# Expert outputs kept in slot order, gathered by GpSimd where they are summed, and the expert stage unrolled

## The diff under test

Result rows stay in slot order: `slots_y` has the layout of `slots_x`, each pair of pages is written by one plain DMA of 256 KB, and the extra floats are gone. The slot numbers are kept for the whole kernel, and GpSimd gathers the four results of a tile with four indirect DMAs of 128 rows, in the retention and in the final sum. A token's slot number is rearranged so that one partition of a pair holds two neighbouring rows. The expert stage has no loop; the gate and up weights have three buffers instead of two, ScalarE copies the two down weights of a pair to partitions 0 to 63 and 64 to 127, and the down matmuls of the pair's two pages use these two halves of the rows and two PSUM banks. GpSimd has no work in the expert stage. In the route the normalised rows of all tiles are kept, so the second copy and the renumbering are left out; the slots are cleared once instead of twice.

```diff
 class Choices:
-    def load(self, sp, t):
...
-        sp.dma_start(self.ring[:, t % self.G], self.y[t]).then_inc(self.sem(f"in{t % self.G}"), 16)
+    def gather(self, pool, t):
         if t >= self.G:
+            pool.wait_ge(self.sem("added"), 2 * self.K * ((t - self.G) // 2 + 1))
+        for i in range(self.K):
+            pool.indirect_dma_start(out=self.ring[:, t % self.G, i, :], in_=self.k.slots.y, out_offset=None,
+                                    in_offset=bass.IndirectOffsetOnAxis(ap=self.k.slot[:, t, i:i + 1], axis=0))\
+                .then_inc(self.sem(f"in{t % self.G}"), 16)
...
 # experts, route stage, GpSimd
+                for j in range(BLK):
+                    t = BLK * n + j
+                    for i in range(K):
+                        pool.indirect_dma_start(out=slots.x, in_=xn[:, t, :], in_offset=None,
+                                                out_offset=bass.IndirectOffsetOnAxis(ap=slot[:, t, i:i + 1], axis=0))\
+                            .then_inc(sem(f"landed{n}"), 16)
...
 # experts, expert stage
+            def store(n):
+                sp.wait_ge(sem("y_kept"), n + 1)
+                sp.dma_start(y_v[n], ytile[:, n % YRING]).then_inc(sem(f"y_out{n % YRING}"), 16)
...
-        @block.gpsimd
-        def _(pool):
-            for n in range(NP):
-                pool.wait_ge(sem("numbers_kept"), n + 1)
-                pool.wait_ge(sem("y_read"), 2 + n + 1)
-                for j in range(2):
-                    pool.indirect_dma_start(
-                        out=slots.y, in_=ytile[:, n % YRING, j, :], in_offset=None, bounds_check=slots.pairs - 1,
...
+            def down(n):
+                pe.wait_ge(sem("ht_ready"), n + 1)
+                pe.wait_ge(sem("wd_ready"), n + 1)
+                if n >= 2:
+                    pe.wait_ge(sem("y_kept"), n - 1)
+                for j in range(2):
+                    rows = slice(j * F, (j + 1) * F)
+                    last = pe.matmul(y_ps[n % 2][:, j, 0:D], ht[rows, n % 2, j * P:(j + 1) * P],
+                                     wd_pair[rows, n % 2, :], start=True, stop=True)
+                last.then_inc(sem("y_full"), 1)
+
+            for s in range(NP + 3):
+                if s < NP:
+                    transposes(s)
+                if 1 <= s < NP + 1:
+                    hidden(s - 1)
+                if s >= 3:
+                    down(s - 3)
...
+            def stage_down(n):
...
+                for j in range(2):
+                    copied = act.activation(wd_pair[j * F:(j + 1) * F, n % 2, :],
+                                            wd[0:F, bass.ds(held[n][j], 1), :].rearrange("p o n -> p (o n)"), ACT.Copy)
...
+            def copy_weights(n):
+                if n % RING == 0:
+                    load_experts(mybir.EngineType.DVE, held, n)
+                if n >= 3:
+                    dve.wait_ge(sem("h_full"), n - 2)
+                for j in range(2):
+                    dve.tensor_copy(weights[:, n % 3, j],
...
 # final sum
+        @block.gpsimd
+        def _(pool):
+            for t in range(NT):
+                choices.gather(pool, t)
...
-            for t in range(NT):
-                choices.load(sp, t)
...
 # retention, GpSimd
+            for t in range(G):
+                choices.gather(pool, t)
             thirds = values.rearrange("p t g (s d) -> p (t g) s d", d=DH)
             pool.memset(thirds[:, :, 1, :], 0.0).then_inc(sem("values_cleared"), 1)
             pool.memset(blocks, 1.0).then_inc(sem("blocks"), 1)
...
-            for h in range(H):
-                layernorm_power(h)
+            choices.gather(pool, G)
+            choices.gather(pool, G + 1)
+            layernorm_power(0)
+            choices.gather(pool, G + 2)
+            choices.gather(pool, G + 3)
+            layernorm_power(1)
...
-            with pool.Fori(0, B - 1) as b:
+            for b in range(B - 1):
+                for t in range(6):
+                    choices.gather(pool, TB * (b + 1) + t)
                 layernorm_power(H * (b + 1))
+                for t in range(6, TB):
+                    choices.gather(pool, TB * (b + 1) + t)
                 layernorm_power(H * (b + 1) + 1)
```

More of the change, by code:

```diff
@@ L471, in experts @@
     arena.at = 0
[L472 to L477, removed]
+    TRING, LRING, HRING = 3, 3, SH + 2
+    xn = arena.take(NT, D)
+    XN_END = arena.at
     sgu = arena.take(KH, 2 * SH * P)
@@ L491, in experts @@
     wgu = arena.take(KH, E, 2 * F)
-    slot = arena.take(NT, K).bitcast(I32)
-    pair = arena.take(NT, K).bitcast(I32)
-    gate = k.gate
+    slot, gate = k.slot, k.gate
     expert_row = arena.take(NX).bitcast(I32)
@@ L506, in experts @@
     slot_f = arena.take(BLK * K)
+    row = arena.take(BLK * K).bitcast(I32)
+    within = arena.take(BLK * K).bitcast(I32)
+    odd = arena.take(BLK * K).bitcast(I32)
     gate_max = arena.take(NT)
@@ L523, in experts @@
     sg = arena.take(2, N)
-    HRING = SH + 2
     sht = arena.take(HRING, N)
     arena.at = at_experts
-    XRING, YRING = 8, 4
-    xin = arena.take(XRING, 2, W)
-    goes_to = arena.take(XRING, 2).bitcast(I32)
+    XRING, YRING, RING = 6, 4, 8
+    xin = arena.take(XRING, 2, D)
     xt = arena.take(2, 2 * KH * P)
-    weights = arena.take(2, 2, KH, 2 * F)
+    weights = arena.take(3, 2, KH, 2 * F)
     sig = arena.take(2, 2 * P)
     ht = arena.take(2, 2 * P)
+    wd_pair = arena.take(2, D)
     ytile = arena.take(YRING, 2, D)
@@ L540, in experts @@
     AHEAD = 2
-    LANDED = 16 * BLK * K // 2
+    LANDED = 16 * BLK * K
+    WD_LOADS = NB + 3
     with ExitStack() as ctx:
@@ L586, in _ @@
[L586 to L601, removed]
+            assert XN_END == NB * BLK * D and SGU_END % D == 0
+            scratch_end = -(-SCRATCH_END // D)
+            load_down(scratch_end, E)
+            for n in range(NB):
+                if n == NB - 3:
+                    sp.wait_ge(sem("tile_expert"), 1)
+                    sp.dma_start(slots.expert.rearrange("(p j) -> p j", j=2), tile_expert_i[0:NX // 2])\
+                        .then_inc(sem("expert_out"), 16)
+                    sp.wait_ge(sem("expert_out"), 16)
+                    sp.dma_start(expert_row[0:1], slots.expert.rearrange("(o n) -> o n", o=1)).then_inc(sem("expert_in"), 16)
+                    sp.wait_ge(sem("picks_done"), NB)
+                    load_down(SGU_END // D, scratch_end)
+                sp.wait_ge(sem(f"landed{n}"), LANDED)
+                load_down(BLK * n, BLK * (n + 1))
@@ L613, in transposes @@
                 for j in range(BLK):
-                    last = pe.transpose(tp[:, j * P:(j + 1) * P], tiles_of(xa, n, ARING)[:, j, h * P:(h + 1) * P],
+                    last = pe.transpose(tp[:, j * P:(j + 1) * P], xn[:, BLK * n + j, h * P:(h + 1) * P],
                                         k.ident[:, :])
@@ L672, in _ @@
             logits(0)
+            transposes(1, 0)
+            transposes(1, 1)
+            logits(1)
+            rank(0)
             pe.wait_ge(sem("shared_w"), 32)
             gate_up(0, 0)
[L675 to L679, removed]
             transposes(2, 0)
             transposes(2, 1)
+            gate_up(0, 1)
             rank(1)
@@ L836, in _ @@
                 if n == 0:
[L837 to L840 removed]
                     power(6, 8)
[L842 to L845 removed]
+            for n in range(NB):
+                pool.wait_ge(sem(f"landed{n}"), LANDED)
         @block.vector
@@ L914, in slots_of @@
                 steps.link(dve.tensor_reduce(slot_f, picked, AX_X, ALU.add))
-                steps.link(dve.tensor_copy(slot[:, BLK * n:BLK * (n + 1), :].rearrange("p t i -> p (t i)"), slot_f))
+                steps.link(dve.tensor_copy(row, slot_f))
+                steps.step(dve.tensor_scalar(within, row, P - 1, None, ALU.bitwise_and))
+                steps.link(dve.tensor_scalar(odd, row, P.bit_length() - 1, 1, ALU.logical_shift_right, ALU.bitwise_and))
+                steps.link(dve.scalar_tensor_tensor(within, odd, float(1 - P), within, ALU.mult, ALU.add))
+                steps.link(dve.tensor_tensor(slot[:, BLK * n:BLK * (n + 1), :].rearrange("p t i -> p (t i)"), row, within,
+                                             ALU.add))
                 dve.sem_inc(sem("slots_ready"), 1)
@@ L955, in name_pages @@
                 dve.sem_inc(sem("tile_expert"), 1)
-            statistics(0)
-            statistics(1)
+            for n in range(5):
+                statistics(n)
             choose(0)
-            statistics(2)
+            statistics(5)
             slots_of(0)
+            choose(1)
+            statistics(6)
+            statistics(7)
+            slots_of(1)
             multiply(0, 0)
-            statistics(3)
-            choose(1)
             multiply(0, 1)
-            statistics(4)
-            slots_of(1)
             pick_gates(0)
@@ L978, in _ @@
                 multiply(n, 3)
-                for m in ((5,), (6, 7))[n] if n < 2 else ():
-                    statistics(m)
```

(119 more changed lines are left out.)

244 lines of the change are left out of this document (39 added, 205 removed).

## The computation

```python
x = x + _L0_attn_a_ref(_layernorm(x), ...)   # time mix
x = x + _L0_ffn_ref(_layernorm(x), ...)      # experts
x = x + _L0_attn_b_ref(_layernorm(x), ...)   # retention
x = x + _L0_ffn_ref(_layernorm(x), ...)      # experts, the same weights

# _L0_ffn_ref: 64 experts of 64 hidden units, 4 chosen for each token, and two shared experts
_, topk_idx = jax.lax.top_k(logits + router_bias, K)
comb = zeros((n, E)).at[arange(n)[:, None], topk_idx].set(topk_scores)
g = silu(einsum('nd,edf->nef', flat, wg))
u = einsum('nd,edf->nef', flat, wu)
routed = einsum('ne,nef,efd->nd', comb, g * u, wd)
return routed + shared
```

## Where the time went without the edit

| | us |
|---|---|
| median of 3 runs | 1937.86 |
| the profiled execution's own time | 1931.83 |
| its span in the trace | 1930.1 |
| PE (TensorE matmul) busy | 1504.1 (78%) |
| DVE (VectorE) busy | 1106.3 (57%) |
| POOL (GpSimd) busy | 860.1 (45%) |
| ACT (ScalarE) busy | 530.0 (27%) |
| mean granted TensorE clock | 0.848 |

### Profiler output for the unedited kernel

One profiled execution on the slowest core, in us unless ns is written; L12 is line 12 of the kernel. 1 busy time (PEld: TensorE's weight loads), 2 busy tenths in 40 slices (PEclk: granted clock), 3 DMA queues, 4 the chain that ended last, 5 costly groups with the idle time before them and its releaser, 6 DMA issues. The chain is left out here.

```text
span 1930.1 us, 26797 instructions
## 1 busy us (share of the span) xinstructions
PE 1504.1 (78%) x7368; PEld 1031.5 (53%) x7369; DVE 1106.3 (57%) x2797; ACT 530.0 (27%) x1007; POOL 860.1 (45%) x860
## 2 busy tenths in 40 slices
PE   6577478998788988828888989768898789888830
PEld 3244345654666766624655565545555567666720
DVE  6676486663444444434857575768574355454538
ACT  5766431221222222203030303132121222232200
POOL 4666557664355555531020202027666156555530
PEclk9887678999878878868897979879899988897865
DMA  9600062225445544235333330052225455554329
GB/s 364 276 1 1 4 259 84 72 93 140 143 129 147 150 128 123 62 92 185 133 133 132 132 132 0 2 236 87 78 87 144 115 144 152 150 150 116 75 100 335
DMA packets 133028, 245.38 MB, mean 127 GB/s; under 512 B 24594, under 2 KB 94278, under 8 KB 132436
## 3 DMA queue, kind: packets, MB, share of 16 engines
q1 hardware_dynamic: 101684, 176.74, 28.9%
q0 software_dynamic: 30720, 67.74, 9.5%
q10 hardware_dynamic: 544, 0.00, 0.0%
HBM read 121.38 MB, written 139.74 MB: 135 GB/s over the span
## 5 line engine op out<-in xcount | busy, mean ns | idle before, releaser
L1057 POOL DMA_INDIRECT pairs_y<-arena x384 | 380.2, 990 | 360.7 <-DVE arena L1159 240.9
L816 POOL DMA_INDIRECT slots_x<-arena x256 | 267.4, 1045 | 128.2 <-issue 72.8
L1090 PE MATMUL moe_eh<-arena 128*128 128x128 f32 x1536 | 252.0, 317 | 69.2 <-DVE arena L1151 64.0
L1090 PEld LDWEIGHTS moe_eh<-arena 128*128 128x128 f32 x1536 | 230.3, 230 | 79.3 <-ACT arena L1123 73.7
L1164 DVE TENSOR_TENSOR arena<-arena,moe_eh 64x256 f32<-64x256 f32 x192 | 81.2, 423 | 319.4 <-PE moe_ey L1103 193.9
L1103 PE MATMUL moe_ey<-arena 64*128 x768 | 248.0, 449 | 1.3 <-DVE arena L1172 1.3
L1123 ACT ACTIVATE arena<-moe_ext 128x512 f32<-128x512 f32 x192 | 114.6, 597 | 256.3 <-PE moe_ext L1079 152.4
L1103 PEld LDWEIGHTS moe_ey<-arena 64*128 64x128 f32 x768 | 146.3, 211 | 45.0 <-issue 11.9
L1079 PE MATMUL moe_ext<-ident,arena 128*128 128x128 f32 x768 | 141.2, 313 | 24.1 <-DMA arena<-slots_x 13.4
L659 PE MATMUL moe_down<-arena 128*128 128x256 f32 x512 | 130.5, 411 | 21.9 <-DVE arena L937 12.8
L1079 PEld LDWEIGHTS moe_ext<-ident,arena 128*128 128x128 f32 x768 | 91.5, 155 | 96.5 <-issue 81.9
(11 more groups left out here) (222 smaller groups left out, 2229.0 us busy)
## 6 DMA issues: line engine op xcount, KB each, us to landing
slots_x<-empty_slots SPq DMA_DIRECT2D x96, 520.0 KB, 8.6
arena<-slots_x SPq DMA_DIRECT2D x192, 260.0 KB
arena<-pairs_y SPq DMA_DIRECT2D x64, 512.0 KB
arena<-w_gu SPq DMA_DIRECT2D x2, 8192.0 KB
pairs_y<-arena POOLq DMA_INDIRECT x384
residual<-x SPq DMA_DIRECT2D x8, 512.0 KB
slots_x<-arena POOLq DMA_INDIRECT x256
out<-residual SPq DMA_DIRECT2D x4, 1024.0 KB
```

Of the source, the lines that this page charges most:

```text
L816: pool.indirect_dma_start(out=slots.x, in_=tiles_of(ring, n, depth)[:, j, :], in_offset=None, out_offset=bass.IndirectOffsetOnAxis(ap=slot ...
L1057: pool.indirect_dma_start(out=slots.y, in_=ytile[:, n % YRING, j, :], in_offset=None, bounds_check=slots.pairs - 1, oob_is_err=False, out_ ...
L1090: last = pe.matmul(h_ps[place % 2][:, j * P:(j + 1) * P], weights[:, place % 2, j, h, :], xt[:, place % 2, (j * KH + h) * P:(j * KH + h + ...
```

## Measured

Run time went up by 4.0%.

| | before | after |
|---|---|---|
| median, us (10 runs each) | 1938.33 | 2015.42 |
| lowest to highest, us | 1929.09 to 1953.91 | 2006.94 to 2029.44 |
| the profiled execution's own time, us | 1931.83 | 2015.39 |
| its span in the trace, us | 1930.1 | 2013.6 |
| mean granted TensorE clock | 0.848 | 0.831 |

The ratio is 1.0401 [1.0367, 1.0435]: 4% slower, where 2.3% faster was predicted. The time is outside the range.

The account below looks back on a forecast made before the run. TensorE, helped by GpSimd, was taken to pace the expert stages, and DMA the old final sum. Expert stages -173, final sum +113, retention +25, route and stage end -10 gave -45 us: 1893 us, between 1815 and 1975 us.

Parts of the forecast that it names:

- The lighter route and the expert stage's end: Routes and end of the expert stages: less route work and no queued scatters should give back some 10 us.
- The retention should lose 25 us: Retention: the first 16 gathers stand ahead of masks and first adds, the next 16 between adds; about 25 us added.
- The expert stages should save 173 us: Both expert stages: 2.7 us a pair instead of 3.60, 2 x 96 x 0.9 = 173 us saved.
- the clock will not be full: Expert stages: TensorE's clock stays below full, one reason for taking 2.7 us a pair.
- The down matmuls on two halves of the rows should overlap: Expert stages: a pair's two down matmuls overlap, their part falling from 1.06 to about 0.6 us.
- The final sum should take 113 us more: Final sum: GpSimd's 128 gathers, one after the other at 1.29 us, take 165 us unhidden; 113 us added.
- The strongest way to a slower kernel: Expert stages: down matmuls hardly overlap, low clock stays, 3.2 us a pair; only 77 us come back, about 1990 us.

## Afterwards

### Why the prediction was wrong

The main cause of the slowdown: the change leaves GpSimd's indirect DMAs in rows of 16 to 32 without a break, and beside such a row TensorE's semaphore updates come late, by up to 20.6 us in the first route, so that VectorE and ScalarE stand idle beside matmuls that the trace shows as ended, and TensorE then waits for them. The two routes grew by 102.3 us and the retention by 71.8; breaking the rows took some 81 and 45 us of this back. The largest single loss, 131.5 us by the gathers in the final sum, had been forecast for the most part, and would not by itself have outweighed the 221.4 us that the expert stages gave back. Waiting for the landing of every four scatters in the routes brought the time from 1.0401 of the kernel before to 1.0031 [1.0000, 1.0062] (1928.5 us); the same behind every four gathers in the retention's loop as well brought 0.9812 [0.9749, 0.9875] (1885.5 us). Pauses of 2 us filled with memsets in the routes alone, without any wait for landing, gave routes of 274 and 273 us instead of 312 and 307.

Step by step:

- *The lighter route and the expert stage's end should give back some 10 us.* This is the step that failed. The route lost a copy and the renumbering, as said, but these were what broke GpSimd's rows. Instead of 10 us less, the routes took 259.0 to 311.7 and 257.0 to 306.6 us, +102.3 us. Work on GpSimd that no engine waits for was taken to cost nothing; what it did to another engine's updates was not thought of. With the rows broken the routes took 268 and 269 us, so some 81 of the 102.3 us are the late updates; the other 22 us, the waits themselves among them, were not separated. The trace of before had a sign of it, waits that no record explains (releaser "remote"), up to 7.7 us long in the first route and 16.5 us in the second, which the prediction did not use.
- *The retention should lose 25 us*, by the first 16 gathers ahead of the masks and by the next ones between the adds. It lost 71.8 us. The part that was thought of was sized well: with waits behind each four gathers of the loop 435.1 us remained against 412.4 before, 22.7 us more, and in that run the adds of the first eight tiles ended 56.1 us into the stage instead of 31.9, 24.2 us later. The 44.8 us that those waits took away (from 479.9 us) are the same fault as in the route.
- *The expert stages should save 173 us, by 2.7 us a pair instead of 3.6.* Right in direction, too small: 221.4 us, 2.58 us a pair in the first stage. TensorE's granted clock came out at 0.96 and 0.98 in these stages, nearly all at the upper of its two levels (2.4 GHz), from 0.82 and 0.84 before; "the clock will not be full" was too careful. TensorE was busy for 84% of the first stage before (299.5 of 358.6 us) and for 86% after (213.0 of 247.4 us). A part of the gain may be the same mechanism as in the routes, the other way round: before, beside GpSimd's scatters, an update of TensorE in the expert stage came 4.3 us late (509.29 to 513.56 us), after none more than 0.03 us. How much that was worth, no run shows; the overlap of the down matmuls was worth about 40 us, and the rest was not separated.
- *The down matmuls on two halves of the rows should overlap*, 1.06 down to about 0.6 us a pair, from start to start. They took 0.63 us. The Trainium skill, in "TensorEngine Tiling (Array Packing)", section "Theoretical Speedup", gives up to 2 times where a small dimension is at most 64. The contraction here has 64 rows, and the trace stays below that bound: 217.3 us busy with both on the same rows and 136.0 us on two halves, 1.6 times. But the stage was no longer bound there: on the same rows it was only some 40 us longer over both stages, because the transposes wait for loaded rows when the rest is fast.
- *The final sum should take 113 us more*, by 128 gathers of 1.29 us one after the other. It took 131.5 us more. The gathers ran for 174.8 us (126.0 busy, 37.8 between them, 11.0 in waits for VectorE's adds), near the 165 us forecast, and 17.7 us, where a few had been allowed for, followed after the last of them for the last adds and the store.
- *The strongest way to a slower kernel* was a pair of 3.2 us, 1990 us in all. That time was near, by an entirely different cause.

The errors partly cancel: with the waits for landing in routes and retention the kernel took 0.981 of the kernel before, close to the 0.977 of the forecast (1893 us). That closeness is luck in part: the expert stages saved more than forecast, while the final sum cost more and the routes were still 11 to 12 us each above those of before.

Three things stay open. By what path the updates are held is not seen in the trace. Whether the pause counts by itself, or that the scatters before it land in it, was not parted: both pauses that helped were long enough for it. And the old route's rows are broken by copies that mostly leave only 0.5 to 0.7 us between two scatters, with pauses of 1.9 us and more only after 4 to 20, and held little; a memset that left 0.39 us after every four did not help. The old order of the scatters and the old size of the rows did not help one by one either (routes of 299 to 305 us); they were not tried together.

### What to carry to other kernels

Indirect DMAs issued by GpSimd cost about 1.27 us for 128 rows of 1 KB: count them in full wherever nothing runs beside them, as in a last stage. Where TensorE feeds other engines meanwhile, break their rows, for example by waiting for the landing of each four (here 1.7 us and more); a row that nobody waits for can still stop engines that do. When a wait on a single core has the releaser "remote", compare the end of the work that it waits for with the time of its semaphore update before looking for any other cause.

### What the runs showed of the hardware

- Updates of semaphores by TensorE came up to 20.6 us after the matmuls' ends (309.6 to 330.2 us), while GpSimd issued 32 indirect DMAs in a row, 0.30 us apart. With a pause of 1.7 to 2 us after every four, no wait in the first route was left with the releaser "remote"; in an expert stage without indirect DMAs no update came more than 0.03 us late, and in the one with two scatters a pair there were such waits of up to 5.2 us.
- The pause need not be idle: 1.99 us of memsets on GpSimd did as well as 1.71 us of waiting (routes of 273 and 269 us), while a break of 0.39 us, or a wait that was already met, did not help (298 to 315 us).
- With 128 gathers of 128 rows of 1 KB the final sum moved 109 GB/s, its stores included, where it had moved 341 GB/s with plain loads of 512 KB; the DMA engines were 0.37 busy. Issue on GpSimd filled 163.8 of the gathers' 174.8 us and set the rate.
